# Segment maximum's table moves issued from ScalarE's queue instead of SP's

### Which function is being tuned?

```python
# layer 0: four heads, softmax over the edges that leave a node
e = leaky_relu(a_src[:, src] + a_dst[:, dst] + fc_b, 0.2)
seg_max = segment_max(e.T, src)
e = exp(e - seg_max.T[:, src])
att = e / segment_sum(e.T, src).T[:, src]
out = segment_sum(att[:, :, None] * hp[:, dst, :], src).mean(heads) + bias
x = layernorm(x + out)
# layer 1: normalised sums over edges;  layer 2: messages from each edge's
# weight and direction (its "record"), summed at dst;  layer 3: two GCN steps
```

### Which lines change?

The wait for all stores of `adst_tiles`, the load of the segment maximum's table and the store of its result leave SP's program. They are placed in ScalarE's program, behind its part of the sorts and the stores of the row keys, ahead of its first attention loads. SP goes from the first round of record lists straight to the other rounds.

```diff
 # SP
             sp.wait_ge(ids_sent, 16)
-            for s in range(SLOTS):
-                sp.wait_ge(adst_out[s], 16 * ITERS)
             record_round(0, True, False)
-            sp.wait_ge(row_keys_made, 3)
-            sp.dma_start(arena[:, 0:NT * HEADS], adst_tiles).then_inc(seg_loaded, 16)
-            sp.wait_ge(seg_done, 1)
-            sp.dma_start(max_tiles, arena[:, 0:NT * HEADS]).then_inc(seg_stored, 16)
             record_loads()
 # ScalarE
                 sort_operands(chunkA, chunkB, LOGC)
+            for s in range(SLOTS):
+                act.wait_ge(adst_out[s], 16 * ITERS)
+            act.wait_ge(row_keys_made, 3)
+            act.dma_start(arena[:, 0:NT * HEADS], adst_tiles).then_inc(seg_loaded, 16)
+            act.wait_ge(seg_done, 1)
+            act.dma_start(max_tiles, arena[:, 0:NT * HEADS]).then_inc(seg_stored, 16)
             for s in range(SLOTS):
                 act.wait_ge(staged_out[s], 16 * ITERS)
             act.wait_ge(seg_stored, 16)
```

### What does the profiler show before the change?

The page is one execution under the profiler, slowest core; times in us unless marked ns, Lnnn a source line. Parts: engine busy times, 40 slices in busy tenths (PEclk is TensorE's granted clock), DMA queues, the critical chain, the costliest instruction groups (busy, mean ns, idle before and its releaser), DMA issues.

```text
span 27567.4 us, 293981 instructions
## 1 busy us (share of the span) xinstructions
PE 10462.8 (38%) x63545; PEld 7879.1 (29%) x63546; DVE 17275.5 (63%) x25284; ACT 5969.5 (22%) x13901; POOL 13400.7 (49%) x14067
## 2 busy tenths in 40 slices
PE   0040000000110000377642377766666777523522
PEld 0030000000100000366532244444444444422421
DVE  9897474559930000488775577777777778554555
ACT  0002121113300000122220033333333334400500
POOL 0287676650047777300016566666656664164065
PEclk6555555555555555688755577777777777555555
DMA  1133434430000000011252300000000002623623
GB/s 13 35 24 28 29 30 29 30 23 0 1 25 7 8 7 8 18 30 30 76 191 69 57 10 10 10 10 10 10 9 9 10 10 32 215 65 52 232 65 62
DMA packets 1751559, 1096.00 MB, mean 40 GB/s; under 512 B 1217323, under 2 KB 1658124, under 8 KB 1750028
## 3 DMA queue, kind: packets, MB, share of 16 engines
q0 software_dynamic: 454272, 412.11, 12.0%
q1 hardware_dynamic: 1089820, 431.09, 6.5%
q10 hardware_dynamic: 207344, 251.51, 2.9%
HBM read 700.94 MB, written 391.12 MB: 40 GB/s over the span
## 4 chain that ended last, share of the span: by engine, by line
DVE 30%; another core or an unknown queue 24%; DVEq 16%; issue 15%; PE 10%; ACT 2%; DMA 2%; ACTq 1%; POOL 0%; SPq 0%; POOLq 0%
DVEq L2477 5%; DVE arena L1750 4%; DVE arena L1749 4%; PE banks L1405 3%; DVE arena L2173 3%; DVE srcs L2472 3%; DVEq L2167 2%; PE banks L1347 2%; DVE hot L2162 2%; DVE arena L1722 2%; DVEq L2205 2%; DVE red L2478 2%; DVEq L495 1%; DVE arena L1567 1%
## 5 line engine op out<-in xcount | busy, mean ns | idle before, releaser
L807 POOL DMA_INDIRECT srcs<-spread,nbx x2808 | 2653.0, 945 | 5878.9 <-issue 3638.9
L785 POOL DMA_INDIRECT gat<-tab,nbr x3328 | 3449.9, 1037 | 2544.7 <-issue 1304.1
L1405 PE MATMUL banks<-w2rows,dsts 128*128 128x384 f32 x6656 | 3538.6, 673 | 1156.9 <-DVE srcs L2472 799.6
L751 POOL DMA_INDIRECT pay<-records,nbr x2560 | 2710.6, 1059 | 2606.5 <-DMA nbr<-ids_dst 1766.6
L785 POOL DMA_INDIRECT gat<-tab,pay x3328 | 3173.5, 954 | 1080.1 <-issue 890.9
L1193 PE MATMUL banks<-ident,arena 128*128 128x128 f32 x2240 | 439.6, 383 | 5795.5 <-DVE arena L1750 2139.5
L2478 DVE TENSOR_REDUCE red<-srcs 128x80 f32<-128x1280 f32 x1664 | 2473.9, 1487 | 151.6
L2173 DVE TENSOR_TENSOR arena<-arena,banks 128x96 f32 (+2 forms) x4472 | 1207.7, 270 | 2141.5 <-remote 969.1
L912 ACT COPY banks<-arena 128x1024 f32<-128x1024 f32 (+1 forms) x1508 | 1325.0, 880 | 4899.7 <-issue 1445.8
L1264 PE MATMUL banks<-srcs,hot 128*128 128x96 bf16 (+1 forms) x11232 | 1169.0, 280 | 3128.0 <-DVE hot L2162 1971.2
L2467 DVE TENSOR_TENSOR srcs<-banks,g_s 128x512 f32<-128x512 f32 x1664 | 1139.3, 685 | 1571.8 <-remote 1145.0
(11 more groups left out here) (394 smaller groups left out, 21816.3 us busy)
## 6 DMA issues: line engine op xcount, KB each, us to landing
spread<-srcs SPq DMA_DIRECT2D x936, 192.0 KB, 2.8
dsts<-key_rows SPq DMA_DIRECT2D x234, 512.0 KB, 4.0
spread<-srcs ACTq DMA_DIRECT2D x468, 204.0 KB, 2.4
staged<-gat SPq DMA_DIRECT2D x416, 148.0 KB
gat<-staged ACTq DMA_DIRECT2D x416, 148.0 KB
dsts<-key_rows ACTq DMA_DIRECT2D x117, 512.0 KB, 4.2
gat<-tab,nbr POOLq DMA_INDIRECT x3328
gat<-tab,pay POOLq DMA_INDIRECT x3328
```

Source lines behind the costliest of these rows:

```text
L751: pool.indirect_dma_start(out=pay[:, s, t, :], out_offset=None, in_=records, in_offset=bass.IndirectOffsetOnAxis(ap=nbr[:, s, t:t + 1], ax ...
L785: pool.indirect_dma_start(out=gatv(s, GC[pas])[:, t, :], out_offset=None, in_=TAB[pas], in_offset=bass.IndirectOffsetOnAxis(ap=row, axis=0 ...
L807: pool.indirect_dma_start(out=chunk_rows(s, c)[:, q, :], out_offset=None, in_=rows, in_offset=bass.IndirectOffsetOnAxis(ap=nbx[:, r, s * X ...
L1405: last = t_.matmul(bank[1 + 2 * (p % 2) + h][:, 0:384], hid_rows[:, s % 2, 2 * p + h, :], w2rows[:, :], start=True, stop=True)
```

### What were the times without the change?

| what | us |
|---|---|
| time, median of 3 runs (20691.62 to 20710.9) | 20693.88 |
| span of the profiled execution | 27567.4 |
| VectorE busy in the span | 17275.5 (63%) |
| GpSimd busy | 13400.7 (49%) |
| TensorE busy | 10462.8 (38%) |
| ScalarE busy | 5969.5 (22%) |

### Did it help?

Change in run time: -0.44%.

| | median, us | runs |
|---|---|---|
| before | 20710.9 (20691.62 to 20713.76) | 5 |
| after | 20625.71 (20595.7 to 20630.18) | 5 |

The ratio is 0.9956 (95% interval 0.9945 to 0.9968): faster by 0.44%, some 85 us, where about 390 us had been forecast. The gain is about a fifth of the forecast one.

A forecast was written before the change was run, and what follows sets the result against it. The prediction took VectorE's chain of sorts, segment maximum and attention as the bound. Attention ending at 6066 + 3527 + 2296 = 11889 us instead of 13472 us saves 1583 us; a quarter, about 390 us, gave 20300 us, range 19400 to 20760.

The forecast's parts named there:

- SP's place in the program holds the record gathers back, and the change frees them: Before attention: SP stands ahead of the segment table's wait, so later gather rounds wait 1766.6 us; the change starts them at 6066 us.
- The record gathers are not on the chain, but slow what runs beside them: Between neighbour gathers and L1 spread: VectorE's sorts, segment maximum and attention form the chain; GpSimd's 3527 us of gathers only slow them.
- An attention step takes 90 us beside the gathers and 5.56 us without them, and the sorts keep 54% of their pace: Gathers falling on attention cost 3310 us; beside sorts and segment maximum instead, they stretch those 1772 us to 3280 us.
- Attention would end 1583 us sooner, and a quarter of that, 390 us, is the likeliest: Attention's end moves from 13472 to 11889 us on the profiled clock; a quarter of that gain was taken for timed runs.
- If attention undisturbed is shorter than the gathers, there is almost no gain: At attention beside the record gathers: undisturbed attention of 2311 us, if shorter than the gathers, would leave almost no gain.
- The slower case: Unprofiled, attention runs almost freely but sorts lose pace beside gathers; a tenth of 1772 us lost makes 20870 us; slower 0.14.
- The moves stay where they are in the chain: The two table moves, under 20 us each, keep their place in the chain after the change.

### Why was the prediction wrong in size?

The main cause of the measured gain: in the kernel before, the record gathers (2,560 indirect DMAs, which GpSimd issued at one per 1.28 us on average) could not start their second round until SP had issued the store of the segment maximum's result at 6242 us, ended at 9505 us, and kept GpSimd from layer 1's chunk gathers, whose rows had been ready since 9422 us. With the change they end at 9001 us, and the chunk gathers start at 9408 us, when the rows are ready. That removes 87 us between the spread's last store and the first chunk gather (89.9 against 3.0 us), and the timed difference is 85 us. In the profiled pair the first chunk gather moved by 103 us; the other 16 us lie ahead of that store. The changed kernel's profiled execution was 30 us faster than its median, and with three rounds of records more, profiled at 20624 us, its gather came 88 us ahead. So most of the 16 us is put down to differences between executions; that is not shown, and a spread shorter by 5 to 10 us without gathers beside it stays possible. With the table moves left on ScalarE's queue and only the record gathers held back until the maximum was stored, the kernel took 20717.68 us, that is, all of the gain was lost.

Point by point:

- *SP's place in the program holds the record gathers back, and the change frees them.* Right. The waits for the lists were 507.7 us in an ordinary execution, 488.5 us of it for the second round's. The execution that the prediction read had 1766.6 us in its place; that is the sum of two waits too, and not the second round's alone.
- *The record gathers are not on the chain, but slow what runs beside them.* This was the first wrong step. At their end they were the chain: in the 89 us between the spread's last store and the first chunk gather VectorE worked 11 us, and three rounds of records more, 96 gathers, cost the kernel before 112 us.
- *An attention step takes 90 us beside the gathers and 5.56 us without them, and the sorts keep 54% of their pace.* Wrong for ordinary executions. Beside the gathers 320 or 321 attention steps ran in 1800 us, 5.6 us a step, in all five that were profiled, against 324 in 1800 us without gathers in the long execution. An exchange instruction of the sorts ran 784 times in 1800 us beside gathers, against 395 in the long one. The slowing belonged to the one execution of 27567 us from which the page before comes, whose timed fellows took 20691 to 20711 us. Its busy sums and instruction counts are those of an ordinary one (VectorE 17275.5 us against 17298.0 us, 293981 instructions in both), but for TensorE's 10462.8 against 9760.6 us. What made that execution slow isn't settled: no run tried it. Its steps beside the gathers show the same idle times over and over (63.9 and 20.0 us on VectorE, 67.6 and 20.8 us on ScalarE), for part of which the trace names no wait, and for the rest a releaser that it can't place.
- *Attention would end 1583 us sooner, and a quarter of that, 390 us, is the likeliest.* This is the step that failed in size, and it carried the whole forecast. Attention lasts 2370 us before and 2371 us after, so the term is nil; the quarter had nothing behind it. The prediction saw that the timed runs must lack much of the slowing, by which the profiled execution was 6873 us longer. That excess could have been placed with the long trace alone. From 1200 us to the maximum's store VectorE was busy for 4789 us. At the 94% busy that it had without gathers this takes some 5080 us, and attention at its pace without gathers 2311 us: some 7390 us in all, where the profiled stretch had 12272 us. So 4880 of the 6873 us lay just there.
- *If attention undisturbed is shorter than the gathers, there is almost no gain.* This was the case that held, and it is where the gain came from. From the store of the maximum on, the record gathers needed 3264 us (6241 to 9505), while attention with the projection, normalisation and spread behind it needed 3181 us (6241 to 9422). The prediction compared the gathers with attention alone and left out that the chunk gathers stand behind both; the gathers' last 84 us were what the earlier start could remove.
- *The slower case: the sorts lose pace beside gathers.* They lost nothing that shows: from 5732 us to the maximum's store 501 us passed after, with gathers beside, and 509 us before, without.
- *The moves stay where they are in the chain.* Right: 1.0001 (0.9992 to 1.001) with the moves on ScalarE's queue and the gathers held back. The Trainium skill, page "DMA: Bandwidth & Descriptors", section "Queues, rings and completion order", has SP's and ScalarE's queues each on rings of the same 16 DMA engines, not on engines of their own. The unchanged time agrees, though no run tells this apart from other reasons for it.

Why 85 us and not the 488 us by which the second round starts sooner: the gathers ended 504 us sooner (9505 to 9001), but the chunk gathers also need the spread, whose last store came at 9405 us. The rest, 406 us, is now idle time of GpSimd. With three rounds of records more put into that gap the changed kernel stayed at 20610.88 us, where the same three rounds took the kernel before from 20716.1 to 20828.04 us.

### What carries over to other kernels?

Set the span of a profiled execution against the timed runs before taking a duration from it. Where it is a third longer with nearly the same busy sums, its waits and rates beside other work aren't those of the timed runs, and scaling them by a guessed fraction isn't an estimate: rebuild the timeline from undisturbed rates, and look where two streams meet. When work off the chain starts sooner, the gain is the smaller of two times: how much sooner it ends, and how far it stood behind the other stream at the next point where both are needed. Here these were 504 and about 87 us. Such a gap is found cheaply by adding a little work to the side stream in both kernels.

### What did the runs show of the hardware?

GpSimd issued most indirect gathers of 128 rows 1.25 us apart (0.94 us and 0.30 us between). Beside attention, with the DMA engines busy for 20% of the time, it was 1.25 us on average (1900 in 2371 us); beside the projection, normalisation and spread, with 65%, it was 1.40 us (578 in 811 us). Attention ran at the same pace with those gathers (321 steps in 1800 us) as without (324). The Trainium skill, page "DMA: Bandwidth & Descriptors", section "SWDGE vs HWDGE vs iDMA", says that software and hardware descriptor queues feed different internal queues of a DMA engine, which takes them in turn; the ordinary executions agree in so far as attention, whose loads go by ScalarE's queue, kept that pace.

One execution of the same instructions took 27567 us instead of 20701 us. In its record gathers a step came once in 90 us with DMA engines busy for 7% of the time, while the granted clock stood at 0.51 there, that is at the level of 1.2 GHz, with 960 matmuls in 2700 us; in attention at its ordinary pace, with 10352 in 1800 us, it was 0.89. VectorE's busy sum was that of an ordinary execution, so what was added is idle time there.
